# Order of score products and selection products in the attention phase of a four-layer kernel

**Profiler page.** The page is one execution under the profiler, slowest core; times in us unless marked ns, Lnnn a source line. Parts: engine busy times, 40 slices in busy tenths (PEclk is TensorE's granted clock), DMA queues, the critical chain, the costliest instruction groups (busy, mean ns, idle before and its releaser), DMA issues. The chain is left out here.

```text
span 1160.4 us, 20843 instructions
## 1 busy us (share of the span) xinstructions
PE 1049.5 (90%) x6287; PEld 812.6 (70%) x6287; DVE 855.7 (74%) x1808; ACT 584.9 (50%) x1047; POOL 612.9 (53%) x547
## 2 busy tenths in 40 slices
PE   3899999999998599999999999999799999993766
PEld 3677777777777587877878787878678888870333
DVE  4566766767666667777677777778689999985996
ACT  2343344344342456655565656655455555642665
POOL 3540550451330256565656556556479899985541
PEclk9799999999999799999999999999899999995555
DMA  5520000000000153222222223122000000000000
GB/s 140 141 59 8 14 16 7 14 15 7 16 5 1 38 161 112 69 87 72 81 66 99 71 84 100 54 91 74 9 1 1 1 0 0 0 1 1 19 27 27
DMA packets 72420, 51.87 MB, mean 45 GB/s; under 512 B 38404, under 2 KB 57094, under 8 KB 72374
## 3 DMA queue, kind: packets, MB, share of 16 engines
q1 hardware_dynamic: 71110, 50.45, 15.1%
q10 hardware_dynamic: 1264, 0.85, 0.3%
HBM read 49.04 MB, written 2.24 MB: 44 GB/s over the span
## 5 line engine op out<-in xcount | busy, mean ns | idle before, releaser
L1025 POOL TENSOR_TENSOR act<-act,WB 128x512 f32<-128x512 f32 (+1 forms) x176 | 227.0, 1292 | 185.6 <-ACT act L987 185.5
L1059 DVE TENSOR_TENSOR HL<-bank,HH 128x512 fp32r<-128x512 f32 x192 | 132.5, 690 | 104.1 <-ACT HH L992 100.5
L992 ACT CAST HH<-bank 128x512 fp32r<-128x512 f32 x192 | 112.7, 587 | 117.2 <-DVE bank L1055 107.4
L636 POOL TENSOR_TENSOR QB<-QH,one 128x512 bf16<-128x512 f32 x64 | 65.0, 1041 | 190.5 <-ACT QH L594 190.3
L987 ACT ACTIVATE act<-bank 128x512 f32<-128x512 f32 x192 | 115.5, 602 | 52.4 <-PE bank L926 46.3
L1055 DVE TENSOR_TENSOR bank<-bank,act 128x512 f32<-128x512 f32 x192 | 132.5, 690 | 8.1 <-POOL act L1025 6.3
L1396 ACT ACTIVATE HH<-bank 128x512 fp32r<-128x512 f32 x128 | 76.8, 600 | 81.5 <-PE bank L1349 80.4
L1212 POOL TENSOR_TENSOR masked<-same,chl 128x512 fp32r<-128x512 f32 x64 | 84.1, 1315 | 17.2 <-DVE same L1203 17.2
L1446 DVE SCALAR_TENSOR_TENSOR HL<-bank,HH 128x512 fp32r<-128x512 f32 x128 | 83.3, 678 | 2.9 <-ACT HH L1396 2.6
L1427 POOL TENSOR_TENSOR acc<-acc,part 128x512 f32<-128x512 f32 x56 | 78.6, 1404 | 7.4 <-DVE part L1454 7.4
L537 PE MATMUL bank<-st_v,PT 128*64 128x130 f32 x1024 | 75.3, 286 | 6.4 <-DVE On L694 4.8
(11 more groups left out here) (246 smaller groups left out, 2658.5 us busy)
## 6 DMA issues: line engine op xcount, KB each, us to landing
WB<-wmem SPq DMA_DIRECT2D x64, 256.0 KB, 3.2
WB<-wmem SPq DMA_DIRECT2D x32, 170.0 KB
X<-in_x SPq DMA_DIRECT2D x4, 512.0 KB, 10.4
st_t<-in_ctx SPq DMA_DIRECT2D x16, 128.0 KB, 2.8
st_v<-in_ctx SPq DMA_DIRECT2D x64, 32.0 KB, 2.1
nat<-in_L_ffn_W SPq DMA_DIRECT2D x4, 512.0 KB
nat<-in_itok_BxS2xS SPq DMA_DIRECT2D x16, 128.0 KB, 3.5
nat<-in_ctx SPq DMA_DIRECT2D x16, 128.0 KB, 7.6
```

The costliest lines, as they stand in the source:

```text
L992: act.copy(HH[0:m, v % HD, :], U2.bank(v)[0:m, :]).then_inc(s_hi, 1)
L1025: pool.tensor_tensor(act1[0:m, v % HD, :], act1[0:m, v % HD, :], WB[0:m, s % SLOTS, :], ALU.mult).then_inc(s_gated, 1)
L1059: dve.tensor_tensor(HL[0:m, v % HD, :], U2.bank(v)[0:m, :], raw(HH[0:m, v % HD, :]), ALU.subtract).then_inc(U2.free, 1)
```

**Timings so far.**

| what | value |
|---|---|
| median of 3 runs | 1162.09 us (1160.78 to 1162.36) |
| profiled execution: time, span | 1162.08 us, 1160.4 us |
| TensorE busy over the span | 1049.5 us (90%) |
| VectorE, ScalarE, GpSimd busy | 855.7, 584.9, 612.9 us |
| attention phase, stretch 140 to 180 us: TensorE, VectorE, ScalarE busy | 38.55, 26.89, 16.52 of 40 us |
| granted TensorE clock in that stretch | 1.00 |
| score products, first and last start | 46.7 and 365.7 us |

**Task.**

```python
# q: layer-normed x, kv: context (64 batches, 64 rows, 64 wide); 16 heads of 64
qh = (q @ Wq).reshape(B, N, NUM_HEADS, HEAD_DIM).transpose(0, 2, 1, 3)
kh = (kv @ Wk).reshape(B, M, NUM_HEADS, HEAD_DIM).transpose(0, 2, 1, 3)
vh = (kv @ Wv).reshape(B, M, NUM_HEADS, HEAD_DIM).transpose(0, 2, 1, 3)
scores = jnp.einsum('bhnd,bhmd->bhnm', qh, kh) * scale
attn = jax.nn.softmax(scores, axis=-1)
out = jnp.einsum('bhnm,bhmd->bhnd', attn, vh)
...
return out @ Wo + bo
```

**Patch.** Within `scoresT` on TensorE, the score products of both banks are issued first, then the wait for the transposed maxima, then the four selection products of the first bank and the four of the second. No product is added or dropped, and the other engines' programs are the same.

```diff
                                         for m, (w, v) in enumerate(((CH, QH), (CL, QH), (CH, QL))):
                                             pe.matmul(to[:, :, b * S:(b + 1) * S], w[:, j * BPT + b, :], v[:, hs, q],
                                                       start=(b == 0 and m == 0), stop=False, skip_group_check=True)
-                                    if i == 0:
-                                        A.wait_read(pe, c * AN + 3 * j + 2)
+                                A.wait_read(pe, c * AN + 3 * j + 2)
+                                for i in range(2):
+                                    to = T.bank(k + i)[:, :].rearrange("p (h q) -> p h q", h=4)
                                     for h in range(4):
                                         ins = pe.matmul(to[:, h, :], sel[:, 4 * i + h, :, :].rearrange("p a c -> p (a c)"),
                                                         mT[:, :], start=False, stop=(h == 3), skip_group_check=True)
```

**Forecast.** TensorE, busy 38.55 of 40 us, and a latency chain closing in each tile were taken as the bound. Per chunk -0.25 us, times seven about -1.8, first chunk 0.3 back: -1.5, giving 1160.6 us, range 1155.5 to 1163.8.

**Outcome.** Change in run time: -0.66%.

| | before | after |
|---|---|---|
| median | 1162.36 us (1160.78 to 1163.37, 5 runs) | 1154.8 us (1152.78 to 1155.96, 5 runs) |
| ratio, 95% interval | | 0.9934 [0.9921, 0.9948] |
| profiled execution: time, span | 1162.08, 1160.4 us | 1152.78, 1151.1 us |
| TensorE busy over the span | 1049.5 us | 1034.3 us |
| period of a chunk (four tiles) in the attention phase | 42.29 us | 41.39 us |

A forecast was written before the change was run, and what follows sets the result against it.

The forecast's parts named there:

- What TensorE saves: Score and selection products on TensorE: three lost steps of 0.10 us each go, about 0.3 us saved per tile.
- the sum: Per chunk -0.25 us, times seven about -1.8 us; the first chunk gives back some 0.3; in all -1.5 us.
- the chain in tiles two and three: Exponentials, cast, subtract, divide before the last value products: starts 0.05 us later, wait grows from 0.32 to about 0.65 us.
- The fourth tile: Last tile of a chunk, full of query products: forecast to gain perhaps 0.1 us, entered as -0.05 us.
- The first tile: First tile of seven chunks, without a turn: the transposed projection VectorE waits for comes 0.3 us earlier, so -0.3 us.
- The rival on the other side: Late first exponential delays every tile's first value products by some 0.15 us; 32 tiles lose about 4 us, 1165; no chance of its own.
- The surcharge of 0.3 us for the first chunk: Term in the total: the first chunk gives back some 0.3 us of the gain of the other seven.
- the chain has slack in most tiles: Case where the latency chain in most tiles has slack: time falls towards 1153 us; no chance of its own given.

**Why the prediction was wrong.**

**What TensorE saves: right.** A return trip is the step from score products to selection products, the step back, and a slow first product behind it. The prediction put about 0.10 us on each of these three, and one return trip less per tile, so 0.3 us a tile. The block from the first score product to the turn (the transposition of the previous tile's output on TensorE) went from 2.47 to 2.18 us. Doubling the number of groups into which the twenty products are cut (eight instead of four per tile) lengthened it to 3.04 us and the kernel to 1181.7 us, against 1161.3 for the kernel before beside it. This is the main cause of the measured 7.6 us: one return trip less per tile saves TensorE 0.29 us, 9.3 us over 32 tiles, and most of it reaches the end. Padding the selection products from 32 to 128 rows, with the order untouched, took two of the three steps off every return trip and brought the kernel to 1146.7 us against 1161.9. So it is mainly the change of row count that was paid for, and not the change from fp32r to bf16: with fp32r selections of 32 rows the step into them stayed at 0.21 us.

**Pairing the exponentials is not the cause.** The changed order also completes both banks together, and the two exponentials then run as a pair. With the exponentials paired but four groups of products kept, the kernel took 1169.5 us, against 1161.3 before: 8 us slower, as the pair began later still.

**Where the sum failed: the chain in tiles two and three.** In these tiles ScalarE exponentiates both banks of scores, then casts the turned output; VectorE subtracts and divides, and only then may TensorE start the last value products. The prediction let the second exponential start 0.60 us after the first and the cast of the turned output 0.60 us after that, so that the chain from there to the last value products moved 0.05 us later, and TensorE's 0.3 us went into a longer wait. Two steps of this failed: the distance of 0.60 us, and the exponential as what the cast waits for.

- ScalarE takes the next instruction sooner than the duration of one tells. A lone exponential lasts 0.60 us, the pair 1.08, so the second starts 0.48 us after the first. The trace of before already had this: a pair of casts lasts 1.07 us there and a lone one 0.59. The prediction used the duration of one instead.
- Before the change the cast did not wait for the exponential. The turn began at 149.01 us and the cast 0.70 us later, at 149.71; directly behind the second exponential, at a distance of 0.48, it could have begun at 149.60. With the selections padded to 128 rows it stood 0.69 us behind the turn and only 0.49 us behind the exponential, and in none of the tiles compared is it nearer to the turn. So it was TensorE's turn that released it, and TensorE's saving moved it earlier, until the pair of exponentials held it: after the change it starts 0.85 us behind the turn and 0.97 us (about twice 0.48) behind the first exponential.

Counted from the first score product, the cast therefore came at 3.03 us instead of 3.17: 0.14 us earlier, where the prediction had its chain 0.05 us later. The wait ahead of the last value products became 0.44 us, not 0.65, and tiles two and three became 0.16 and 0.17 us shorter, not 0.05 longer. That a part of the saving stays behind in these tiles was right in kind, but it is about half of it, not all and more. Issuing the eight selections first in tiles one to three, which spreads the exponentials out again, gave this half back: the cast then came at 2.78 us, tiles two and three were 0.25 and 0.27 us shorter again, and the kernel took 1148.8 us against 1161.3. Of the 0.25 us, 0.09 come from a shorter block on TensorE (2.09 us) and 0.16 from the cast, which the exponentials no longer held up.

**The fourth tile** was to gain 0.05 us in the sum and gained 0.27. Here TensorE does not wait for the chain behind the cast: it starts the query products 4.31 us behind the first score product before and 4.00 after, and its next wait, for VectorE, stays at 0.31 us, so its saving is passed on nearly whole. The run with the exponentials paired but four groups kept bears this out: its cast came 0.37 us later than before, its query products at the same 4.31 us, and its fourth tile took 22.28 us, as before.

**The first tile** was right: -0.29 us against -0.3 forecast.

**The rival on the other side** was that the late first exponential holds up the first value products of every tile. It did not occur: in the third tile these began 3.20 us behind the first score product instead of 3.49, earlier by all that TensorE saved.

**The sum.** Per chunk -0.90 us instead of -0.25. Of the 0.65 us between them 0.43 lie in tiles two and three and 0.22 in the fourth. Times eight this is -7.2 us, against -7.6 measured; the prediction counted seven chunks. The surcharge of 0.3 us for the first chunk could not be seen, since the granted clock in its first tile differed between the executions (mean over 50 to 55 us 0.58 before, 1.00 after).

**The branch that was named but left outside the range** was that "the chain has slack in most tiles" and the time falls towards 1153. The time came close to that, and the range should have reached it, but not by slack: the last value products still waited, 0.44 us, for a chain that had itself moved earlier.

**What to carry to other kernels.**

Count on TensorE the changes between kinds of product, not only the products: here each return trip between 128-row and 32-row products cost about 0.3 us beside 1 us of useful steps, and a tile had two of them. Grouping the kinds removed one of the two; padding the small products to the full row count took about 0.2 us off each. Grouping delays whatever waits for the first group, so look at who reads it first; padding did not delay it, and gave twice the gain (15.2 us). When instructions of one engine come to stand directly behind each other, take their distance from a merged pair in the trace (1.08 us for two) rather than from the duration of one (0.60 us).

**What the runs showed of the hardware.**

- A selection product of 32 rows next to score products of 128 rows: 0.10 to 0.11 us extra on the way in and again on the way out. With 128 rows, zeros included, both vanish although the types still differ, and the selection products themselves are not slower (four and the step back 0.21 us).
- The first score product after selections is followed by the next one after 0.20 to 0.22 us instead of 0.12, with equal types as with equal rows; behind the `max` products it is 0.23 us. Why stays open.
- The 32-row selection products of 128 columns took 0.27 us more per four in fp32r than in bf16 (0.59 against 0.32 us with the step back).
- ScalarE: 128x512 exponentials last 0.60 us alone and start 0.48 us apart in a pair. The Trainium skill, page "ScalarE: Activation LUTs", section "What ACT_TABLE_LOAD costs", states that back-to-back ACTIVATEs overlap by about 93 ns; the overlap here is 0.12 us (0.60 - 0.48), somewhat more, and the measurement decides.
